# A two-layer mixer with fused feed-forward: another order on ScalarE and VectorE around the units o and the sums that free banks

**Profile.** One profiled execution on the slowest core, in us unless ns is written; L12 is line 12 of the kernel. 1 busy time (PEld: TensorE's weight loads), 2 busy tenths in 40 slices (PEclk: granted clock), 3 DMA queues, 4 the chain that ended last, 5 costly groups with the idle time before them and its releaser, 6 DMA issues.

```text
span 1187.0 us, 19093 instructions
## 1 busy us (share of the span) xinstructions
PE 1120.6 (94%) x7020; PEld 1058.6 (89%) x7020; DVE 912.7 (77%) x1670; ACT 607.3 (51%) x1243; POOL 4.7 (0%) x17
## 2 busy tenths in 40 slices
PE   6578999999999999999999999999999999999998
PEld 4468899999999999999999999999999999999998
DVE  5876777877787787778788777778777777877774
ACT  6544554554554555455455555545545545554541
POOL 1000000000000000000000000000000000000000
PEclk9678999999999999999999999999999999999999
DMA  9731545444445544454554445454444445444421
GB/s 349 222 51 46 145 137 149 118 111 110 130 138 144 132 133 108 105 140 135 148 131 130 111 98 147 134 149 121 118 113 116 139 143 146 119 108 110 111 54 72
DMA packets 118048, 152.03 MB, mean 128 GB/s; under 512 B 21836, under 2 KB 91980, under 8 KB 117804
## 3 DMA queue, kind: packets, MB, share of 16 engines
q1 hardware_dynamic: 117348, 148.63, 46.5%
q10 hardware_dynamic: 608, 2.20, 0.5%
HBM read 80.87 MB, written 35.95 MB: 98 GB/s over the span
## 4 chain that ended last, share of the span: by engine, by line
PE 75%; DVE 14%; ACT 5%; issue 3%; DMA 2%; SPq 1%; DVEq 0%; ACTq 0%
PE M L1227 34%; PE F L1176 8%; PE F L1133 6%; PE H L1227 5%; PE G L1227 5%; ACT F L408 3%; PE F L1103 3%; PE F L1104 2%; PE F L1105 2%; PE M L1163 2%; DVE x L738 2%; PE F L1163 2%; DVE Xd L750 2%; DVE x L873 1%; PE M L1258 1%
## 5 line engine op out<-in xcount | busy, mean ns | idle before, releaser
L1227 PE MATMUL M<-Wsh,yh 128*128 128x384 f32 x896 | 314.8, 351 | 6.3 <-DVE x L899 2.2
L1227 PE MATMUL M<-Wsl,yh 128*128 128x384 f32 x896 | 304.0, 339 | 0.0
L1227 PE MATMUL M<-Wsh,yl 128*128 128x384 f32 x896 | 303.5, 339 | 0.0
L1227 PEld LDWEIGHTS M<-Wsh,yh 128*128 128x128 f32 x896 | 169.4, 189 | 17.8 <-DVE x L899 13.4
L773 DVE STREAM_TRANSPOSE yr<-F 128x512 f32<-128x512 f32 x126 | 90.1, 715 | 122.6 <-PE F L1176 72.7
L1227 PEld LDWEIGHTS M<-Wsl,yh 128*128 128x128 f32 x896 | 169.9, 190 | 2.9
L1227 PEld LDWEIGHTS M<-Wsh,yl 128*128 128x128 f32 x896 | 169.1, 189 | 0.0
L408 ACT ACTIVATE yh<-yr 128x1024 fp32r<-128x1024 f32 (+1 forms) x127 | 119.7, 944 | 41.3 <-DVE yr L788 30.9
L495 ACT ACTIVATE F<-M,cbX 128x128 f32<-128x128 f32 x260 | 72.4, 341 | 73.3 <-PE M L1163 73.3
L408 ACT ACTIVATE xTh<-xTr 128x1024 fp32r<-128x1024 f32 x64 | 67.1, 1052 | 76.7 <-DMA xTr<-in_xT_dram 76.7
L495 ACT ACTIVATE F<-F,cbX 128x128 f32<-128x128 f32 x248 | 69.0, 341 | 71.7 <-PE F L1163 71.7
(11 more groups left out here) (202 smaller groups left out, 2493.3 us busy)
## 6 DMA issues: line engine op xcount, KB each, us to landing
x<-in_xP_dram SPq DMA_DIRECT2D x64, 516.0 KB, 4.2
Xr<-x SPq DMA_DIRECT2D x512, 64.5 KB, 2.5
out_dram<-x SPq DMA_DIRECT2D x64, 516.0 KB, 3.0
xTr<-in_xT_dram SPq DMA_DIRECT2D x64, 512.0 KB, 3.9
agb<-agb_scratch SPq DMA_DIRECT2D x31, 128.0 KB, 3.3
Wsr<-in_Wsd_dram SPq DMA_DIRECT2D x4, 768.0 KB, 16.6
agg_scratch<-stage ACTq DMA_DIRECT2D x1, 2048.0 KB, 10.3
agg<-agg_scratch SPq DMA_DIRECT2D x60, 32.0 KB, 3.3
```

The source lines that it names most:

```text
L1227: last = pe.matmul(dst, w[:, y, k, :], m, start=fresh and n_ == 0, stop=k == 3 and n_ == 2, skip_group_check=True)
```

**Timings so far.**

| | before |
|---|---|
| time, median of 3 runs | 1187.49 us |
| time of the profiled execution | 1188.69 us |
| its span | 1187.0 us |
| TensorE matmuls busy | 1120.6 us (94%) |
| TensorE weight loads busy | 1058.6 us (89%) |
| VectorE busy | 912.7 us (77%) |
| ScalarE busy | 607.3 us (51%) |
| mean granted TensorE clock | 0.982 |
| TensorE's share of the chain that ended last | 75% |
| VectorE's, ScalarE's, issue, DMA | 14%, 5%, 3%, 2% |

**Computes.**

```python
# layer 0: 1x1 convolution whose weights are mixed per sample, then a low-rank product
agg_w = einsum('bk,koi->boi', att, weight)          # att: softmax of a small MLP of cond_128
h = einsum('boi,bih->boh', agg_w, x) + agg_b[:, :, None]
x = x + einsum('bsd,od->bso', h, A @ B.T) + bias    # rank 128
...
# layer 1: grouped convolution of 9 taps, then a dense product and a routed low-rank one
h = conv(x, weight9, groups=4, pad=4) + (c @ c_weight.T)[:, :, None] + fside[None, :, None]
logits = h @ gate_w.T + expert_bias                 # 4 experts
base = einsum('bth,oh->bto', h, W_up)               # 1024 x 1024
z = einsum('nh,erh->ner', h, lora_A); d = einsum('ner,ehr->neh', z, lora_B)
x = x + base + d[argmax(logits)]
```

**Patch.**

- ScalarE: `bias(it + 2, 0)`, which fills the bank of the first unit `o`, goes ahead of `zt(2 * it)`. The copies of the convolution input's second half, one function so far, are split in two (`xsr` for the raw samples, `xsd` for the differences), and `bias(it + 2, 2)` goes between them.
- VectorE: `f12` of a stage goes to the end of its own stage, ahead of `xd(it + 2, 0)`, and not to the start of the next. The differences of the second half are split in two (`xd1`, `xd2`), with `addx(it + 2, 0)` between them. `addx(it + 2, 1)` goes ahead of `f11` and `fG`.
- TensorE: `unit_u(it + 2, 1)`, `unit_tu` and `unit_v`, and also `unit_c(it + 1, 2)` with `unit_p(it + 1, 3)`, and `unit_c(it + 1, 3)`, come one row later.

No instruction is added or left out.

```diff
@@ scalar
+            def xsr(s):
+                if s >= NS:
+                    return
+                act.wait_ge(d_rx[1], 128 * (s + 1))
+                act.wait_ge(p_c, 4 * s + 2)
+                copy(XH(s, 1)[:, 2], raw(s, 1)[:, :, 1:128:2])
+
+            def xsd(s):
+                if s >= NS:
+                    return
+                act.wait_ge(v_d, 2 * s + 2)
+                copy(XH(s, 1)[:, 0:2], XD(s, 1)[:, 0:2]).then_inc(a_xs, 1)
...
                 pc(it + 1, 1)
+                bias(it + 2, 0)
                 zt(2 * it)
-                bias(it + 2, 0)
                 bias(it + 2, 1)
+                xsr(it + 1)
                 bias(it + 2, 2)
-                xs(it + 1, 1)
+                xsd(it + 1)
                 bias(it + 2, 3)
@@ vector
+            def xd1(s):
...
+                dve.tensor_tensor(XD(s, 1)[:, 0], x_[:, :, 0:128:2], x_[:, :, 1:128:2], ALU.subtract)
+
+            def xd2(s):
...
+                dve.tensor_tensor(XD(s, 1)[:, 1], x_[:, :, 2:129:2], x_[:, :, 1:128:2], ALU.subtract).then_inc(v_d, 1)
...
             f21(0)
+            f12(0)
             xd(2, 0)
             for it in range(1, NS):
-                f12(it - 1)
                 S4(it)
...
                 ty(it + 1, 1)
-                xd(it + 1, 1)
+                xd1(it + 1)
                 addx(it + 2, 0)
+                xd2(it + 1)
+                addx(it + 2, 1)
                 f11(it)
                 fG(it)
-                addx(it + 2, 1)
                 addV(it)
...
                 f21(it)
+                f12(it)
                 xd(it + 2, 0)
-            f12(NS - 1)
@@ tensor
-                    if n == 8:
+                    if n == 9:
                         unit_u(it + 2, 1)
-                    if n == 10:
+                    if n == 11:
                         unit_tu(it + 2)
-                    if n == 12:
+                    if n == 13:
                         unit_v(it + 2)
...
-                    if n == 33:
+                    if n == 34:
                         unit_c(it + 1, 2)
                         unit_p(it + 1, 3)
-                    if n == 36:
+                    if n == 37:
                         unit_c(it + 1, 3)
```

More of the change, by code:

```diff
@@ L750, in xd @@
                 dve.tensor_tensor(d_[:, 1], x_[:, :, 2:129:2], x_[:, :, 1:128:2], ALU.subtract).then_inc(v_d, 1)
+            def xd1(s):
+                if s >= NS:
+                    return
+                dve.wait_ge(d_rx[1], 128 * (s + 1))
+                dve.wait_ge(p_c, 4 * s + 2)
+                x_ = raw(s, 1)
+                dve.tensor_tensor(XD(s, 1)[:, 0], x_[:, :, 0:128:2], x_[:, :, 1:128:2], ALU.subtract)
+            def xd2(s):
+                if s >= NS:
+                    return
+                x_ = raw(s, 1)
+                dve.tensor_tensor(XD(s, 1)[:, 1], x_[:, :, 2:129:2], x_[:, :, 1:128:2], ALU.subtract).then_inc(v_d, 1)
             def xs(s, q):
```

**Outcome.** The edit saved 4.3% of the run time.

The changed kernel took 1136.86 us (median of 4 runs, 1136.15 to 1137.68) against 1187.52 us for the kernel before in the same session: a ratio of 0.9571, with a 95% interval of 0.9555 to 0.9588, or 50.7 us less.

What follows compares the result with a forecast made beforehand. TensorE was taken to bound the steady part, with four repeating stops of 1.72 us a stage. Winning 1.5 us of them over 30 stages gave 45 us, so 1143 us, between 1133 and 1160 us.

Steps and rivals of the forecast that it cites:

- TensorE bounds a stage, and the four stops lie on its path: Steady part: TensorE's matmuls busy 34.16 of 34.9 us a stage, VectorE 27.36, ScalarE 18.28; all four stops on TensorE's path.
- The first bias copy had over a microsecond to come forward: ScalarE: its bank was free at 622.93 us, the copy began about 624.3 us; going ahead of zst gives the 0.7 us needed.
- The stop told as "issue": TensorE, ahead of one unit o: 0.70 us in each stage, while ScalarE's two bias copies are still running.
- The other unit o waited for its bias copy: TensorE: a 0.42 us stop, its bias copy behind addx(1), which stood behind f11 and fG and now goes ahead.
- the last convolution unit for its copies: TensorE: a 0.19 us stop ahead of a convolution unit; one more row gives its copies time.
- `f12` would end about 1 us earlier: VectorE: put ahead of two differences, f12 ends about 1 us earlier, where the block needing its bank needs 0.4 us.
- The stated danger: f12 delays the differences, S4 and low part of x, stopping TensorE over 1.72 us a stage; at 1.9 us, about 1193 us.
- A unit u one row later keeps its distance from its input: TensorE: moving unit u one row later keeps its distance from its input, as TensorE comes earlier by about the same time.
- Of 1.72 us of stops a stage, 1.5 us would be won: TensorE's four stops, 1.72 us a stage: 1.5 us counted as won, over 30 stages 45 us.
- As some stops will shrink to small ones: The reason given for counting only 1.5 of the 1.72 us of TensorE's stops a stage as won.

**Why the prediction was right, and which term was too small.**

The forecast was 1143 us, between 1133 and 1160 us; the measured time is 1136.9 us.

**The main cause.** In the kernel before, TensorE stopped at four places in every stage: ahead of the first unit o for a bias copy (0.7 us), ahead of the last unit o for another (0.4 us), ahead of the block whose bank `f12` frees (0.4 us), and ahead of the last convolution unit (0.2 us). The Trainium skill, page "Perfetto Trace Analysis", section "Optimization Strategy", says to find the gaps on the engine to be filled and the instruction whose semaphore ends each, and that a gap which keeps repeating can mean too little SBUF or PSUM; here the gaps do repeat and banks are shared, but the order alone closed them, with no bank added. The change moves the instruction that each stop waited for ahead of others that TensorE did not need yet, or moves the unit a row on. All four stops went from the trace (24 each in 850 us before, one single stop of their kind in 800 us after), a stage shrank from 34.80 to 33.10 us, and the time fell by 50.7 us. With single parts taken back, only the stop that belonged to the part came back:

| taken back alone | us | costs | a stage, us | stop that came back, in 24 stages |
|---|---|---|---|---|
| first bias copy behind zst | 1154.6 | 17 | 33.73 | 17.0 us |
| `addx(1)` behind `f11` and `fG` | 1149.3 | 12 | 33.53 | 10.1 us |
| `f12` behind the differences | 1147.9 | 11 | 33.46 | 10.2 us |
| last convolution units a row earlier | 1144.2 | 7 | 33.35 | 4.8 us |
| u's second half, tu, v a row earlier | 1149.3 | 13 | 33.47 | 9.7 us (23 stages), new |
| the two differences, and the two copies, side by side | 1147.1 | 10 | 33.42 | 7.5 us |
| nothing (the changed kernel) | 1136.9 | | 33.10 | |

The length of a stage is the median distance between successive starts of `f12` in the trace. The upper four are the four stops of the kernel before. Their costs add up to 47 us of the 50.7 us, but each cost is known only to some 3 us. The stages say it more sharply: the four lengthen one by 0.63, 0.43, 0.36 and 0.25 us, together 1.67 us, where all changes together shortened it by 1.71 us (34.81 to 33.10 us by the same measure). So the four stops add up, and make nearly the whole gain.

The fifth and the sixth row are conditions and not further gains: with either undone, part of the gain is lost to a stop. The stop ahead of the last unit o comes back when `addx(1)` goes back, and also, shorter, when the pairs are put together again: it takes both to close that one stop.

**TensorE bounds a stage, and the four stops lie on its path.** Right. VectorE's 27.4 us and ScalarE's 18.4 us of work a stage still fit into 33.10 us, and TensorE's share of the chain that ended last rose from 75% to 90%.

**The first bias copy had over a microsecond to come forward, where 0.7 us was needed.** Right. Before, it began 0.48 us after the transpose of the expert part on TensorE (matmul at 623.78 us, copies from 624.26 us); after, 0.83 us ahead of it (631.13 and 631.96 us), and it ended 0.87 us ahead of the unit o. The transpose's row in the kernel before:

```profile
623.78 0.27 PE L1240 MATMUL M<-ident,zs 128*96 128x128 f32 x1
```

**The stop told as "issue" was put down to ScalarE's bias copies.** Right: with nothing but that copy put back behind zst, a stop of 0.7 us told as "issue" returned in each stage.

**The other unit o waited for its bias copy, behind `addx(1)`, and the last convolution unit for its copies.** Right: with `addx(1)` alone put back, the stop of 0.42 us ahead of the last unit o returned, and with the last convolution units alone a row earlier, their stop of 0.20 us.

**`f12` would end about 1 us earlier, where 0.4 us was needed.** Right. It began 1.31 us after the stage's first block into G (609.81 and 608.50 us), and now begins 0.20 us after it (617.24 and 617.04 us), 1.1 us earlier. The rows of that block, of the first difference, of the low part of x and of the unit u in the kernel before:

```profile
608.50 0.30 PE L1227 MATMUL G<-Wch,yh 128*128 128x292 f32 x1
...
608.61 0.68 DVE L749 TENSOR_TENSOR Xd<-Xr 128x512 f32<-128x512 f32 x1
...
611.61 1.22 DVE L706 TENSOR_TENSOR xTl<-xTr,xTh 128x1024 fp32r<-128x1024 f32 x1
...
613.05 0.28 PE L1103 MATMUL F<-xTh,Bh 128*128 128x256 f32 x1
```

The stated danger, that `f12` would hold back the differences, S4 and the low part of x for more than 1.72 us, came only to a small part: the differences began 0.68 us after that block and not 0.11 us, but S4, the sum behind them, took the place that `f12` had left, and the low part of x began 3.21 us after the block and not 3.11 us (620.25 and 617.04 us; 611.61 and 608.50 us), 0.10 us later.

**A unit u one row later keeps its distance from its input, since TensorE comes earlier by about the same time.** The reason is right: the closed stop ahead of `f12`'s block is about 0.4 us, as long as a row, and u begins 4.54 us after the block into G, where it began 4.55 us after it. But the distance was not kept: the low part of x ended 0.22 us ahead of u before and ends 0.11 us ahead of it now, since it comes 0.10 us later. The row also carries more than the prediction said of it: with u, tu and v a row earlier, the kernel took 1149.3 us, with a stop of about 0.4 us a stage ahead of u. A quarter of the gain depends on this row, though it removes no stop of the kernel before.

**The sum put between the two differences, and the bias copy put between the two copies.** The prediction did not price them. With each pair side by side again the kernel took 1147.1 us, 10 us more, by a stop of 0.3 us a stage ahead of the last unit o. Both pairs were put back at once, so the share of each is open.

**Of 1.72 us of stops a stage, 1.5 us would be won, over 30 stages, 45 us.** This is the term that was too small. The stage shrank by 1.70 us, over 30 stages, which gives 51 us and 1136.5 us; 1136.9 us was measured, where 1143 us was predicted. "As some stops will shrink to small ones" did not happen: after the change only four single stops, 2.0 us in 800 us, are left of 41.4 us in 850 us. The reason can be read from the margins: the bias copy ends 0.87 us ahead of its unit and `f12` 0.86 us ahead of its block, so that these stops are closed with time to spare; the fourth bias copy ends 0.70 us ahead of its unit o, and the copies for the last convolution unit 0.15 us ahead of it (644.09 and 644.24 us). The discount was a guess with no row behind it.

**What to carry to other kernels.**

Where one engine bounds the work and the lists are fixed by hand, list its stops by who released them: one that comes back once in every stage, with the same length, is worth its length, as the weight loads show it, times the stages, and the cure is to ask what stood ahead of the releaser on its own engine and whether anybody waited for it. Closing a stop makes the bounding engine early for everything behind it, so the next inputs need their margin too: here a move of u by one row kept 13 us, though it closes no stop of the old trace. And one stop can need two moves: the one ahead of the last unit o came back with either of two parts taken back. So add up the stops once, and not the parts of the change. If each moved instruction comes forward by more than its stop is long, count the whole stop, as it came out here.

**What the runs showed of the hardware.**

- The first matmul after a stop is slow. After a stop ahead of a unit o, the first matmul took 0.47 us and the next began 0.32 us later (641.01 and 641.33 us, with the first bias copy put back); the same matmul without a stop took 0.40 us, and the next began 0.24 us later (632.60 and 632.84 us). Some 0.1 us is lost beside the stop itself.
- A short stop costs more than its record on the matmul side. That stop is 0.41 us there and lengthened the stage by 0.63 us. The matmul ahead of it is recorded for 0.34 us (640.27 us), though the next one begins about 0.17 us later where nothing stops; 0.41 us, these 0.17 us and the 0.08 us of the slow first matmul make 0.66 us. The weight loads tell the price better: 0.71, 0.42, 0.42, 0.20, 0.42 and 0.31 us by their records, in the order of the table, against 0.63, 0.43, 0.36, 0.25, 0.37 and 0.32 us in the stage.
- Durations of instructions that follow each other on ScalarE or VectorE overlap in the records: on ScalarE a copy that took 1.05 us was followed by the next after 0.95 us (640.60 and 641.55 us, with the pairs side by side), and on VectorE a difference of 0.68 us by the next after 0.60 us (617.72 and 618.32 us, in the changed kernel). A sum of durations comes out too long, here by about 0.1 us at each step. It is part of why 0.6 us was estimated for the stop with the pairs side by side, which measured 0.3 us.
